# The normalising pass of a layer norm moved from VectorE to ScalarE in an eight-core RWKV block

### What does this kernel compute?

```python
xn = _layernorm(x, axis=-1)                     # (x - m) / sqrt(v + 1e-5)
s = _L0_attn_ref(xn, ...)                       # RWKV time mixing
g = _silu(_L0_ffn_ref(xn, ...))                 # quantised FFN with LoRA
x = x + s * g
...
# time mixing
xx = jnp.pad(x, ((0, 0), (1, 0), (0, 0)))[:, :-1, :]
xk = x * time_mix_k + xx * (1.0 - time_mix_k)   # xv and xr alike
k = jnp.einsum('btc,dc->btd', xk, Wk)           # v and r alike
sr = jax.nn.sigmoid(r)
rwkv = sr * wkv(time_decay, time_first, k, v)
return jnp.einsum('btc,dc->btd', rwkv, Wo)
...
# feed-forward
h = qat_lora_linear(hidden_states, W_fc, b_fc, A_fc, B_fc)     # 1024 -> 4096
h = jax.nn.gelu(h, approximate=False)
h = qat_lora_linear(h, W_proj, b_proj, A_proj, B_proj)         # 4096 -> 1024
```

### What does the change do?

The subtraction and multiplication of each tile by mean and inverse deviation, one VectorE `tensor_scalar`, becomes one ScalarE `activation` that computes scale * x + bias. Its bias, minus the mean times the inverse deviation, comes from a new one-column VectorE operation, in a column of `SM` of its own for each tile.

```diff
                 t = V(lambda e, tb=tb: e.reciprocal(
                     aggr2[:, tb:tb + 1, 1:2], aggr2[:, tb:tb + 1, 1:2]), deps=[ts_])
-                xnt[tb] = V(lambda e, tb=tb, sl=tb % 2: e.tensor_scalar(
-                    xnn[:, tb * 1024:(tb + 1) * 1024],
-                    xld[:, sl * 1024:(sl + 1) * 1024],
-                    SM[:, 48 + 2 * tb:49 + 2 * tb], SM[:, 49 + 2 * tb:50 + 2 * tb],
-                    ALU.subtract, ALU.mult),
+                bc = (81, 82, 83, 94)[tb]
+                t = V(lambda e, tb=tb, bc=bc: e.scalar_tensor_tensor(
+                    SM[:, bc:bc + 1], SM[:, 48 + 2 * tb:49 + 2 * tb], -1.0,
+                    SM[:, 49 + 2 * tb:50 + 2 * tb], ALU.mult, ALU.mult),
+                    deps=[t])
+                xnt[tb] = S(lambda e, tb=tb, sl=tb % 2, bc=bc: e.activation(
+                    out=xnn[:, tb * 1024:(tb + 1) * 1024],
+                    in_=xld[:, sl * 1024:(sl + 1) * 1024], func=AF.Identity,
+                    scale=SM[:, 49 + 2 * tb:50 + 2 * tb], bias=SM[:, bc:bc + 1]),
                     deps=[t] + ([st[i - 1]["T_pe"]] if (i > 0 and tb == 0) else []))
             c["xn"] = xnt
```

### Where does the old version spend its time?

The page is one execution under the profiler, slowest core; times in us unless marked ns, Lnnn a source line. Parts: engine busy times, 40 slices in busy tenths (PEclk is TensorE's granted clock), DMA queues, the critical chain, the costliest instruction groups (busy, mean ns, idle before and its releaser), DMA issues.

```text
span 6926.5 us, 53957 instructions; the slowest of 8 cores (6902.6 to 6926.5 us)
## 1 busy us (share of the span) xinstructions
PE 3679.7 (53%) x15461; PEld 1535.3 (22%) x15461; DVE 2631.1 (38%) x2841; ACT 1927.3 (28%) x2162; POOL 1173.2 (17%) x950
## 2 busy tenths in 40 slices
PE   2000000005584848575766767575848494948485
PEld 1000000002231323132322222232313131313232
DVE  0377887772505041414232332324141505050503
ACT  2045655662221212122222222222212122212121
POOL 0000000001304040404040404031212213040402
PEclk9999999999796979787878788787879696969697
DMA  3521001112232323232333232332323232323242
GB/s 103 192 79 55 37 36 55 37 37 90 71 112 73 116 75 111 81 102 93 94 101 105 90 105 85 99 94 91 101 85 106 83 110 79 116 73 116 67 128 81
DMA packets 247922, 616.71 MB, mean 89 GB/s; under 512 B 31329, under 2 KB 31538, under 8 KB 244546
## 3 DMA queue, kind: packets, MB, share of 16 engines
q1 hardware_dynamic: 219986, 512.59, 23.8%
q10 hardware_dynamic: 27648, 100.68, 4.4%
HBM read 554.44 MB, written 58.72 MB: 89 GB/s over the span
## 4 chain that ended last, share of the span: by engine, by line
PE 38%; DVE 32%; POOL 11%; DMA 10%; issue 5%; ACT 3%; DVEq 1%; ACTq 0%; POOLq 0%; SPq 0%
PE P_big L910 13%; PE P_big L968 13%; PE P_big L700 4%; DVE s_sb L420 4%; DVE EH L420 4%; POOL EH L821 4%; DMA xres<-xd 3%; DVE PQ L815 3%; DVE PQ L639 3%; DVE s_sb L831 3%; PE P_big L916 2%; POOL mixA L663 2%; DVE EH L843 2%; POOL psc L656 2%; POOL psc L660 2%
## 5 line engine op out<-in xcount | busy, mean ns | idle before, releaser
L910 PE MATMUL P_big<-xn_ct,wfc_buf 128*128 128x512 bf16 x4096 | 972.8, 380 | 0.7 <-DMA wfc_buf<-wfc_s 0.6
L968 PE MATMUL P_big<-h_sb,wpj_buf 128*128 128x512 bf16 x4096 | 906.2, 379 | 0.0
L991 DVE TENSOR_TENSOR s_sb<-s_sb,g_s 128x512 f32<-128x512 f32 x128 | 88.6, 692 | 1762.2 <-ACT g_s L986 1762.2
L700 PE MATMUL P_big<-mixB,wv_buf 128*128 128x512 bf16 x1024 | 415.2, 584 | 403.3 <-ACT EH L727 403.3
L922 ACT ACTIVATE h_sb<-P_big,bfc_c,scl 128x512 bf16<-128x512 f32 x512 | 398.1, 777 | 661.3 <-PE P_big L916 659.6
L968 PEld LDWEIGHTS P_big<-h_sb,wpj_buf 128*128 128x128 bf16 x4096 | 390.2, 98 | 485.5 <-issue 32.3
L700 PE MATMUL P_big<-mixA,wk_buf 128*128 128x512 bf16 x1024 | 324.0, 485 | 316.5 <-ACT EH L727 175.5
L910 PEld LDWEIGHTS P_big<-xn_ct,wfc_buf 128*128 128x128 bf16 x4096 | 358.6, 98 | 482.8 <-issue 120.0
L821 POOL TENSOR_TENSOR EH<-EH,vU 128x512 f32<-128x512 f32 x128 | 248.4, 1940 | 1216.6 <-DVE PQ L815 1216.6
L589 DVE RECIPROCAL SM<-SM 128x1 f32<-128x1 f32 x64 | 10.5, 164 | 1127.5 <-ACT SM L586 1127.5
L632 POOL TENSOR_TENSOR SM<-xn_ct,prevc 128x8 f32<-128x8 bf16 x16 | 3.7, 233 | 2484.7 <-ACT xn_ct L617 2484.2
(11 more groups left out here) (146 smaller groups left out, 5712.9 us busy)
## 6 DMA issues: line engine op xcount, KB each, us to landing
wfc_buf<-wfc_s SPq DMA_DIRECT2D x512, 256.0 KB, 2.6
wpj_buf<-wpj_s SPq DMA_DIRECT2D x256, 512.0 KB, 3.9
xld<-xd ACTq DMA_DIRECT2D x64, 512.0 KB, 4.1
wk_buf<-wk_s SPq DMA_DIRECT2D x128, 256.0 KB, 4.1
wv_buf<-wv_s SPq DMA_DIRECT2D x128, 256.0 KB, 2.9
wr_buf<-wr_s SPq DMA_DIRECT2D x128, 256.0 KB, 3.0
wo_buf<-wo_s SPq DMA_DIRECT2D x128, 256.0 KB, 2.7
xres<-xd ACTq DMA_DIRECT2D x64, 512.0 KB, 4.3
```

The source lines that it names most:

```text
L700: last = T(lambda e, db=db, cb=cb, p=pcols: e.matmul(p, buf[:, (db % 3) * 1024 + cb * 128: (db % 3) * 1024 + cb * 128 + 128], rhs_of(cb), ...
L910: T(lambda e, fb=fb, cb=cb, p=pcols: e.matmul(p, wfc_buf[:, (fb % 3) * 1024 + cb * 128: (fb % 3) * 1024 + cb * 128 + 128], xn_ct[:, cb * 5 ...
L968: mm = T(lambda e, fb=fb, ha=ha, fq=fq, p=pcols: e.matmul(p, wpj_buf[:, (ha % 3) * 2048 + fq * 128: (ha % 3) * 2048 + fq * 128 + 128], h_b ...
```

### What were the times without the change?

| | before |
|---|---|
| time, median of 3 | 6935.75 us (6934.07 to 7035.47) |
| profiled execution, own time | 6928.06 us |
| span of its slowest core | 6926.5 us |
| spans of the 8 cores | 6902.6 to 6926.5 us |
| mean granted TensorE clock | 0.853 to 0.857 of full |
| TensorE matmul busy | 3679.7 us (53%) |
| VectorE busy | 2631.1 us (38%) |
| ScalarE busy | 1927.3 us (28%) |
| GpSimd busy | 1173.2 us (17%) |

### Faster or slower?

Run time went up by 0.89%.

The changed kernel is slower by a little less than one per cent: the ratio to the kernel before is 1.0089 (95% interval 1.0074 to 1.0104), about 62 us of 6940. Its undisturbed executions took 6999.74, 7000.32, 7000.76, 7007.90 and 7025.10 us. (In more than half of its executions a die was granted less TensorE clock, which takes the plain median of all ten timed ones to 7126.76 us; the ratio leaves these out.) The profiled execution took 6999.74 us, with spans of 6969.6 to 6998.2 us by core. The forecast was 6990 us.

The account below looks back on a forecast made before the run. The prediction took one serial chain per chunk, not an engine's load, as the bound. A 3.0 us later second load and 0.6 us for the last tile made 3.6 us, 16 times 58 us: 6990 us, range 6955 to 7025.

Parts of the forecast that it names:

- The limit: Once per chunk, 16 times, TensorE idles until the chunk's last normalisation is written, 19.54 us in the chunk shown.
- The order of issue: On ScalarE, two input-tile loads issue behind the new passes: the first leaves 1.2 us later, the second 3.0.
- The gain on tile 0: VectorE, without tile 0's pass, reaches tile 1's statistics about 0.65 us sooner.
- One term: The new ScalarE pass over 1024 columns in each tile: about 1.09 us, estimated between 512 and 2048 columns.
- the 3.6 us forecast for a chunk: Loss before TensorE's transposes: second load 3.0 us later, plus 0.6 us for the last tile; 16 times makes 58 us.
- The risk of table switches: ScalarE's table might switch at each square root: some 8 us more per chunk, about 7120 us in all.
- The strongest way to the other side: TensorE rests longer per chunk, then gets 0.012 more mean clock: about 50 us back, about 6940 us, no change.

### Why was the prediction right?

**The main cause.** The change costs 62 us (ratio 1.0089) because the normalising passes of tiles 1 and 2 now stand on ScalarE ahead of the DMA issues that load tiles 2 and 3. Both loads lie on the one chain that TensorE waits for in every chunk, and each now leaves 2.4 us after the square root ahead of it instead of 0.4. With all four passes left on ScalarE and only the two issues put ahead of them, the ratio to the kernel before fell to 1.0013, and TensorE's sixteen waits for the layer norm, one in each chunk, fell from 386.6 to 324.0 us (323.8 before). With the passes of tiles 1 and 2 alone back on VectorE the ratio was 1.0005.

**The limit was named rightly.** The prediction said that one serial chain bounds this stretch: the statistics, square root, reciprocal and normalisation of four tiles and the loads between them, with TensorE idle until the last is done. The waits of TensorE for the normalised tile grew by 62.8 us and the kernel by 62.

**The order of issue was named rightly.** The prediction put the first of the two late loads 1.2 us later and the second 3.0; in the chunk compared, counted from the square root of tile 0, they are 1.34 and 3.33 us later. The first is issued 0.08 us after the end of tile 1's pass in the changed kernel, though its slot had been free for 3.0 us (the pass of tile 0 ended at 4107.51, the issue is at 4110.55). The Trainium skill's page "DMA: Bandwidth & Descriptors", section "Anatomy of one DMA — SWDGE (gpsimd) path", says that a DMA's semaphore wait happens on the issuing sequencer before dispatch. The trace agrees, with those 0.08 us.

**What holds the issue back is in part the program's own wait.** In both kernels the code that emits the instructions adds to every one on ScalarE, a DMA issue included, a wait for the ScalarE operation ahead of it. An issue on ScalarE therefore waits for its place in the program, behind a pass that itself waits for VectorE's bias, and then for the end of that pass. An issue on SyncE gets no such wait. No run drops the wait alone, so how the 2.0 us divide between the place and the wait is not shown; the 1.24 us of the pass itself may belong to the wait.

**The gain on tile 0 was named rightly.** With tile 0's pass off VectorE, the next statistics start sooner; forecast 0.65 us, measured 0.66.

**One term was mis-sized.** The prediction took 1.09 us for the ScalarE pass, from a line between a 512-column and a 2048-column operation; it took 1.24. Three of the four passes are on the chain, those of tiles 1, 2 and 3, and 3 x 0.15 = 0.45 us per chunk is about the gap of 0.39 between the 3.6 us forecast for a chunk and the 3.99 measured in the one compared. (In 16 chunks 3.99 would be 64 us, beside 62 measured.) The two operations of the line differ in more than length. The longer one reads its bias from a column of SBUF with one value for each partition, and the shorter one has no such operand. Operations of 2048 columns stood in the kernel before with such a bias, with such a scale (`scl`) and with neither (the mean in ns is the second number behind the first bar):

```profile
L416 ACT ACTIVATE PQ<-EH,SM 128x2048 f32<-128x2048 f32 x112 | 224.2, 2002 | 65.3 <-DVE EH L420 37.1 <-DVE EH L412 27.9
...
L434 ACT ACTIVATE PQ<-EH 128x2048 f32<-128x2048 f32 x16 | 30.6, 1910 | 45.8 <-DVE EH L430 45.8
...
L405 ACT ACTIVATE s_sb<-s_sb,scl 128x2048 f32<-128x2048 f32 x16 | 32.0, 2001 | 108.2 <-DMA s_sb<-w_wpj 59.8 <-DMA s_sb<-w_wfc 48.4
```

The bias operand costs 92 ns and the scale operand 91. From 630 ns for 512 columns and 1910 for 2048, both without such an operand, 1024 columns take 1057 ns; two operands of 92 ns, scale and bias, make it 1241 by this estimate, and 1239 was measured. The profile before held the right price. The Trainium skill's page "ScalarE: Activation LUTs", section "What ACT_TABLE_LOAD costs", states about 93 ns for each such operand, and the 91 and 92 ns of these rows agree.

**The risk of table switches did not come.** A table load is ScalarE's switch to another set of functions. The prediction left any new one out of its sum without giving a reason, and priced it as a risk. None came: the square root has 16 loads of 1283 ns in both kernels, one per chunk, and the pass has none. The Trainium skill's page "ScalarE: Activation LUTs", section "Table sets: the hidden batching unit", says that identity, the new pass's function, is in every set, and the trace agrees: no load stands between square root and pass.

**The clock gave back little, if anything.** The strongest way to the other side was that TensorE, resting longer, is granted more clock afterwards: 0.012 more in the mean, for some 50 us. The mean clock of the profiled core was 0.855 before and 0.853 after. The feed-forward matmuls took 972.8 and 906.2 us before, and 972.9 and 906.3 after. The matmuls of the products k, v and r of the reference follow the wait, in a stretch at a lower clock (0.61 on average in the 31 us measured there before). They took 997.1 us before and 980.5 after on the profiled cores; but over all eight cores they took 988.3 and 982.3 us on average, and the cores of one execution differ by 23 and 35 us. So a credit of a few us can't be ruled out, one of 50 can.

**The order of issue had cost time already.** This the prediction did not price, though it said that the slot was long free. With only the issues of the loads of tiles 2 and 3 moved to SyncE, the kernel before took 0.9889 (0.9856 to 0.9922) of its time, some 77 us less, and the changed kernel 0.9914 (0.9881 to 0.9946). The Trainium skill's page "DMA: Bandwidth & Descriptors" says under "Issuing engines are not separate DMA queues" that several issuing engines save only the sequencer's time to initiate. Here the measured saving is larger: 77 us over 32 loads is 2.4 us each, an estimate, beside 0.33 us for an issue. In this kernel the engine that issues decides when the transfer may start: the load itself took 3.5 or 3.6 us from issue to landing (medians) in either case, and the gain is the wait before it.

### What carries over to other kernels?

Before an operation is moved to an engine that also issues DMAs, look at what stands behind it in that engine's order: a load that is on the critical chain pays for every operation put ahead of it, with all the waits of that operation. Look too at whether the program makes the issue wait for the end of the operation ahead of it, as this one does. Put such an issue ahead of the pass, or on an engine that has nothing to do at that point. Price an activation by rows with the same number of per-partition operands, not by its length alone.

### What did the runs show of the hardware that was not expected?

TensorE's granted clock falls during the wait and not after it. Windows of the trace before give the stretch, its us, the busy us of TensorE, its weight loads, VectorE, ScalarE and GpSimd, then the granted clock as a share of full speed, the DMA share and GB/s. The first is the end of the first feed-forward product, the second the layer norm's gap, and the last three are that gap in parts:

```profile
3994.55:4063.51 68.96, 68.80 (x289) 25.25 (x288) 1.62 (x4) 26.07 (x34) 0.00 (x0) 1.00 0.44 122
4063.51:4082.89 19.38, 0.00 (x0) 0.03 (x1) 8.69 (x17) 3.23 (x6) 0.00 (x0) 0.58 0.17 55
...
4063.51:4070.00 6.49, 0.00 (x0) 0.00 (x0) 2.74 (x7) 2.64 (x4) 0.00 (x0) 0.75 0.00 0
4070.00:4076.00 6.00, 0.00 (x0) 0.00 (x0) 2.65 (x6) 0.29 (x1) 0.00 (x0) 0.50 0.29 87
4076.00:4082.89 6.89, 0.00 (x0) 0.03 (x1) 3.30 (x6) 0.29 (x1) 0.00 (x0) 0.50 0.24 77
```

Under steady matmuls the level was the full 2.4 GHz; in the gap, with TensorE idle, the mean was 0.58, and from 4070 us to the end of the gap 0.50, which is 1.2 GHz. In these runs a longer rest is more time at the low level. The Trainium skill's page "TensorE: Matmul & The Clock Gate", section "What's actually happening", says that the default state is throttled and that activity releases it; the trace agrees. The mean clocks of the runs fit this: 0.853 to 0.857 in the kernel before, 0.859 to 0.863 where the gap was shortest (the kernel before with its loads issued by SyncE) and 0.851 to 0.855 in the changed kernel. Sixteen gaps that are 63 us longer in sum, at 0.50, would take a mean of 0.855 to 0.852, an estimate from the waits, and 71 us less of them would make it 0.859.
